# Moving five small row loads from SyncE's DMA queue to GpSimd's

## What was changed

The helper that issues the five loads is moved from SyncE to GpSimd. SyncE's line of loads goes from the second piece of W1 straight to the third. GpSimd issues the five loads right behind `constants()`, ahead of `row_shift(0)`. Destinations, sizes, the semaphore and those that wait for it are the same.

```diff
@@ SyncE
-            def load_first_rows():
-                sp.dma_start(first_rows[1:2, 0:D], g1[0:1, :]).then_inc(first_rows_loaded, 16)
-                sp.dma_start(first_rows[1:2, D:2 * D], g2[0:1, :]).then_inc(first_rows_loaded, 16)
-                sp.dma_start(first_rows[2:3, 0:D], b2[0:1, :]).then_inc(first_rows_loaded, 16)
-                sp.dma_start(first_rows[2:3, D:2 * D], beta2[0:1, :]).then_inc(first_rows_loaded, 16)
-                sp.dma_start(first_row3[:, 0:D], beta1[0:1, :]).then_inc(first_rows_loaded, 16)
...
             load_w1(0, 0)
             load_w1(0, 1)
-            load_first_rows()
             load_w1(0, 2)
             load_w1(0, 3)
             load_x(1)
@@ GpSimd
+            def load_first_rows():
+                pool.dma_start(first_rows[1:2, 0:D], g1[0:1, :]).then_inc(first_rows_loaded, 16)
+                pool.dma_start(first_rows[1:2, D:2 * D], g2[0:1, :]).then_inc(first_rows_loaded, 16)
+                pool.dma_start(first_rows[2:3, 0:D], b2[0:1, :]).then_inc(first_rows_loaded, 16)
+                pool.dma_start(first_rows[2:3, D:2 * D], beta2[0:1, :]).then_inc(first_rows_loaded, 16)
+                pool.dma_start(first_row3[:, 0:D], beta1[0:1, :]).then_inc(first_rows_loaded, 16)
...
             constants()
+            load_first_rows()
             row_shift(0)
             row_shift(1)
```

## What the kernel has to compute

```python
for l in range(3):
    si = x @ attn_w[l, :d]
    sj = x @ attn_w[l, d:]
    scores = si[:, :, None] + sj[:, None, :] + attn_b[l]
    scores = jnp.where(scores >= 0, scores, 0.2 * scores)
    scores = jnp.where(mask, scores, -jnp.inf)
    attn = jax.nn.softmax(scores, axis=-1)
    agg = jnp.einsum('bij,bjd->bid', attn, x)
    h = layernorm(x + agg, g1[l], beta1[l])
    ff = jax.nn.gelu(h @ W1[l] + b1[l], approximate=False) @ W2[l] + b2[l]
    x = layernorm(h + ff, g2[l], beta2[l])
return layernorm(x_in + x)
```

## Baseline

| what | value |
|---|---|
| time, median of 3 runs | 199.61 us (199.52 to 199.72) |
| the profiled execution's own time | 199.58 us |
| its span on core 1, the slowest | 197.9 us (the cores: 194.1 to 197.9) |
| mean granted TensorE clock, core 1 | 0.988 |
| busy on core 1 | PE 180.6, DVE 151.8, ACT 134.3, POOL 127.1 us |
| SyncE's queue (q1) | 8202 packets, 11.28 MB |
| ScalarE's queue (q10) | 52 packets, 0.02 MB |

### Profiler output for the unedited kernel

How to read it: one execution, slowest core, us unless ns; L and a number is a source line. 1 busy time by engine, 2 the same in 40 slices (tenths; PEclk the granted TensorE clock), 3 DMA queues, 4 the chain that set the end, 5 groups by cost and what they waited for, 6 DMA issues and landing times.

```text
span 197.9 us, 4181 instructions; the slowest of 8 cores (194.1 to 197.9 us)
## 1 busy us (share of the span) xinstructions
PE 180.6 (91%) x1406; PEld 149.8 (76%) x1406; DVE 151.8 (77%) x423; ACT 134.3 (68%) x315; POOL 127.1 (64%) x181
## 2 busy tenths in 40 slices
PE   7799979999999999899979999998999999996940
PEld 3336458889898987798868887887898888876830
DVE  1523999476496787986995999978939899989782
ACT  3335887999568999895459979973995891432400
POOL 4003786857777699699936397594595469673532
PEclk9999999999999999999999999999999999999995
DMA  4899999990000000000000000000000000101011
GB/s 132 149 236 299 325 247 156 181 329 28 2 3 0 0 7 0 0 0 3 0 3 0 0 5 2 0 0 3 0 0 3 2 2 3 55 0 56 0 53 53
DMA packets 8275, 11.56 MB, mean 58 GB/s; under 512 B 538, under 2 KB 5949, under 8 KB 8254
## 3 DMA queue, kind: packets, MB, share of 16 engines
q1 hardware_dynamic: 8202, 11.28, 21.8%
q10 hardware_dynamic: 52, 0.02, 0.0%
HBM read 10.25 MB, written 1.05 MB: 57 GB/s over the span
## 4 chain that ended last, share of the span: by engine, by line
PE 46%; DVE 20%; POOL 17%; issue 7%; ACT 5%; DMA 2%; ACTq 0%; POOLq 0%; DVEq 0%
PE f_bank L460 17%; PE f_bank L490 15%; PE agg_bank L425 4%; DVE junk L1018 4%; DMA col_rows<-in_L_gnn_beta 2%; DVE bs L1056 2%; POOL x_new L1467 2%; DVE g_lo L1088 2%; POOL x_new L1460 2%; POOL rs L1409 2%; POOL w_lo L1379 2%; DVE n_lo L1079 2%; PE pt_bank L405 2%; PE f_bank L353 2%; DVE x_new L1115 1%
## 5 line engine op out<-in xcount | busy, mean ns | idle before, releaser
L791 ACT ACTIVATE g_full<-f_bank,consts 128x256 f32<-128x256 f32 x96 | 40.0, 473 | 24.3 <-PE f_bank L460 24.0
L460 PE MATMUL f_bank<-n_hi,w_hi 128*128 128x256 f16 x192 | 52.4, 273 | 3.5 <-DVE n_lo L1079 3.5
L460 PE MATMUL f_bank<-n_hi,w_lo 128*128 128x256 f16 x192 | 52.3, 273 | 0.0
L460 PE MATMUL f_bank<-n_lo,w_hi 128*128 128x256 f16 x192 | 52.3, 273 | 0.0
L490 PE MATMUL f_bank<-w_hi,g_full 128*128 128x256 f16 x184 | 50.2, 273 | 1.4 <-DVE x_new L1094 1.1
L490 PE MATMUL f_bank<-w_lo,g_full 128*128 128x256 bf16 x184 | 50.1, 273 | 0.0
L490 PE MATMUL f_bank<-w_hi,g_lo 128*128 128x256 f16 x184 | 50.1, 273 | 0.0
L1088 DVE TENSOR_TENSOR g_lo<-g_full 128x512 bf16<-128x512 f32 x33 | 29.5, 897 | 11.1 <-ACT g_full L791 10.9
L460 PEld LDWEIGHTS f_bank<-n_hi,w_hi 128*128 128x128 bf16 x192 | 18.8, 98 | 6.5 <-DVE n_lo L1079 4.5
L490 PEld LDWEIGHTS f_bank<-w_hi,g_full 128*128 128x128 bf16 x184 | 18.0, 98 | 4.7 <-issue 1.5
L1018 DVE SCALAR_TENSOR_TENSOR junk<-x_new,attn_row 128x256 f32<-128x256 f32 x32 | 18.3, 613 | 4.1 <-POOL x_new L1467 4.1
(11 more groups left out here) (109 smaller groups left out, 379.8 us busy)
## 6 DMA issues: line engine op xcount, KB each, us to landing
w_in<-in_L_gnn_W SPq DMA_DIRECT2D x4, 1024.0 KB, 14.0
w_in<-in_L_gnn_W SPq DMA_DIRECT2D x8, 256.0 KB, 8.4
x_in<-in_x SPq DMA_DIRECT2D x4, 256.0 KB, 8.9
adj_in<-in_adj SPq DMA_DIRECT2D x4, 256.0 KB, 9.0
out<-x_new SPq DMA_DIRECT2D x3, 256.0 KB, 2.1
attn_row<-in_L_gnn_attn_w SPq DMA_DIRECT2D x2, 256.0 KB, 12.5
g_row<-in_L_gnn_g SPq DMA_DIRECT2D x2, 256.0 KB, 11.5
shift_row<-in_L_gnn_b SPq DMA_DIRECT2D x1, 256.0 KB, 9.1
```

Source lines behind the costliest of these rows:

```text
L460: mm = pe.matmul(f1_bank[q % BANKS][:, i, :], a[:, l, k, c * P:(c + 1) * P], b[w % 2][:, k, :], start=(k == 0 and j == 0), stop=(k == KD - ...
L791: a = act.activation(g_full[q % GBUFS][:, i, :], f1_bank[q % BANKS][:, i, :], ACT.Gelu, bias=b1_col[:, l, c:c + 1])
```

## Timing with the edit

New time over old: 1.0165, so slower.

| | before | after |
|---|---|---|
| time, median of 4 runs each | 199.67 us (199.52 to 200.86) | 202.69 us (201.75 to 202.92) |
| ratio to before, 95% interval | | 1.0165 (1.0123 to 1.0207) |
| span of the profiled execution's slowest core | 197.9 us (core 1) | 201.2 us (core 4) |

What follows compares the result with a forecast made beforehand. The prediction took TensorE's own order to bound the kernel where the change acts. Loads gained and loads moved each counted 0, summing to 0: forecast 199.7 us, range 198.8 to 201.1.

Steps and rivals of the forecast that it cites:

- TensorE's order bounds the start: At the kernel's start, TensorE's own order sets the chain; the five rows are needed by 11.23 us, sooner gains nothing.
- GpSimd has the time for five issues: GpSimd's 5.33 us idle gap after its last constant (2.79) holds five issues; at 0.34 us each, done at 4.5.
- The rows land within 4.86 us: Landing as slow as `col_rows`, 4.86 us, puts the last row there at 9.4, 1.9 us before its use; cost 0.
- Loads issued 2 us sooner are worth 0: SyncE's later loads go out about 2 us earlier; graph 1's x comes sooner but is off the chain, so 0.
- The smaller way to slower: At the start, W1 pieces issued sooner hold up `col_rows`; no size given, slower in all had chance 0.36.
- The strongest way to slower: GpSimd's issues cost about 1 us each, row lands at 12.7, TensorE stands 1.4 us: 201.0 us; slower in all 0.36.

## Afterwards

### Why the prediction was wrong

The main cause: TensorE, which sets the chain at the start, finished its filler matmuls at 10.50 us on the slowest core and then stood still until 14.26 us for the last of the five rows, whose spreads come next in its order. That row was issued by GpSimd at 5.26 us and took 8.95 us to land, because by then SyncE had issued eight loads of 0.25 MB, 2 MB in all, and was at the pieces of W2, while only 1.1 MB had been moved by 6 us (1, 238 and 313 GB/s in the first three stretches of 2 us). With SyncE held back behind graph 0's loads until the rows were there, so that 15 GB/s were moved from 4 to 6 us, the same row, issued by GpSimd at the same moment, landed in 1.6 us. With GpSimd's issues alone put 1.7 us earlier the kernel took 200.38 us, a ratio of 1.0021, and the loss was gone within the interval.

- **TensorE's order bounds the start, and it needs the rows when its matmuls on zeros end.** Right. The spreads began 3.03 us later (14.26 against 11.23), the first feed-forward matmul 2.96 us later, the slowest span ended 3.3 us later. Nothing behind it made the delay good.
- **GpSimd has the time for five issues.** Right for GpSimd's own work, too small for the rows. An issue was taken as 0.34 us, from SyncE's, and was 0.71 for the first and 0.47 to 0.49 for the others, from 3.12 us on. GpSimd was through at 5.75 us and waited on until 7.36. But the last issue started at 5.26, 0.8 us after the 4.5 from which the landing was counted.
- **The rows land within 4.86 us, as the columns on ScalarE's queue did.** This is the step that failed. It put the last row in SBUF at 9.4 us, 1.9 us before its use; measured were 6.3 to 9.0 us over the cores, and a landing at 14.2 on the slowest. Of the 4.85 us between, 4.09 are the landing (8.95 for 4.86) and 0.76 the later issue (5.26 for 4.5). The 4.86 us belonged to a transfer issued at 2.00, when SyncE had issued 0.5 MB and was at the first pieces of W1, and were carried over to one issued past 5 us. It was called a slow landing and so taken for a bound. How long a small transfer takes depends on what is in flight with it: the five rows on GpSimd's queue took 1.7 to 1.9 us in a quiet stretch late in the kernel, 3.1 to 7.6 us at the start with SyncE's loads as before, 5.9 to 9.0 us at the start with SyncE's bulk sooner.
- **Loads issued 2 us sooner are worth 0.** Right for what they bring: graph 1's x let VectorE go on at 12.06 instead of 13.91, and nothing on the chain had waited for it. Wrong as a sum, since they also stand in the way. When SyncE kept five dummy row loads at the old place, so that its bulk went out no sooner, the loss fell from 1.65% to 0.72% (0.41% to 1.04%).
- **The smaller way to slower: the pieces of W1, issued sooner, hold up the columns (`col_rows`).** Not what happened. On the slowest core TensorE did not wait for the columns at all, and on the others 1.43 us at most, against 1.32 before. The crowding that was looked for on the columns hit the rows themselves.
- **The strongest way to slower.** It named the right wait, TensorE standing still for a last row that lands too late, but got there by issues of 1 us each with the same 4.86 us behind them, and gave 201.0 us. With issues half as dear and a landing nearly twice as long the time came to 202.69 us, above the range of 198.8 to 201.1.
- **Not the choice of queue alone.** Rows on ScalarE's hardware queue, the last issued by 4.03 us, brought the time back to a ratio of 1.0006 (0.9974 to 1.0037), and rows on GpSimd's queue, the last issued at 3.56 us, to 1.0021 (0.9980 to 1.0062). With the last row issued on ScalarE's queue at 5.6 to 8.0 us the kernel took 0.65% longer (0.30% to 1.01%). On either queue it is the late issue that costs. Left open is whether GpSimd's queue adds something of its own at the same moment.
- **TensorE's clock.** It fell to its lower level (a granted clock of 0.50) on the slowest core after the idle stretch. But from the softmax transposes to the first feed-forward matmul that core needed 12.53 us, and one that kept the full clock 12.47, so it is no part of the 3 us worth naming.

### What to carry to other kernels

A small load that something waits for is priced by when it is issued and by what is in flight then, not by its size or by another small load that was issued earlier. Here 1 KB took 1.6 us or 8.95 us from the same instruction at the same moment, and put 1.7 us earlier it no longer held up the kernel. Moving it from the middle of a busy queue to an engine that is free later can place it behind more bulk than before, above all when its old queue closes the gap and issues that bulk sooner. Before such a move, look for the landing of a small transfer issued at the new moment, and put small loads ahead of the bulk on whatever queue can issue them first.

### What the runs showed of the hardware

- One instruction, 1 KB from GpSimd, landed in 1.6 us, 1.7 us, 5.1 us or 8.95 us, by what else was in flight. A queue of its own did not shield it. The Trainium skill (DMA: Bandwidth & Descriptors, "Queues, rings and completion order") says that each DMA engine takes turns between its queues a packet at a time. The 8.95 us against 1.6 us show that a row is delayed by the bulk of another queue all the same; at which point of its way, no run here shows.
- The issue is held up too when much is in flight: a row load took ScalarE 0.28 us near 3.6 us, and up to 2.50 us near 5 us; SyncE's four pieces of W1 took 1.97 us together from 1.71 us on, its four pieces of W2, of the same size, 4.28 us from 4.71 us on.
- A row of 1 KB was 2 packets on SyncE's queue and 32 on GpSimd's.
- Two cores idle for 3.8 and 3.6 us at the same place came out with granted clocks of 0.50 and 1.00 (16 to 20 us).
